# Causal mask added by VectorE inside the row maximum instead of by a TensorE product

## The chip, the cores and the metric

The kernel runs on the eight cores of one Trainium2 chip, cores 0 to 3 on one die and 4 to 7 on the other. Four sequences of 1024 rows and 512 columns are computed, two cores to a sequence. There is no exchange between cores. The metric is the device time of the slowest core, in microseconds (us), as the median of several runs.

## The reference, cut to what matters

Each sequence passes a Mamba block with an MLP (the first 80% of the time), and then the attention layer, the only part that the change touches:

```
Q, K, V  from layernorm(x) @ (Wa * column scales), 16 heads of 32 channels
scores = einsum('bhtd,bhsd->bhts', Q, K) / sqrt(32)
scores = where(causal, scores, finfo.min)
attn   = softmax(scores)
x      = x + (attn @ V, heads joined) @ Wp
```

So each query must see its own key and earlier ones only, in the softmax's maximum as well as in its exponents.

## The kernel before, in words

Everything here is in `stage45`. A core has 512 queries of its sequence in four slots of 128 rows. Slot i may see the first 256 * (i + 1) keys, since the two cores take alternate blocks of 128 rows. Heads go four at a time: ITS = 4 iterations of four heads (`hh`).

**Scores and maxima.** For each iteration there are 24 score products, s0 to s23, six to a head: slot 0 (256 keys), slot 1 (512), slot 2 in two pieces (512, then 256), slot 3 in two pieces (512, 512). `score` multiplies queries by keys into a PSUM bank with the queries on partitions (L2253). In the four of six pieces that reach the diagonal a second product follows (L2256): the identity times `mask_q`, 256 columns of bf16, which adds -1e30 where the key is hidden. `maximum` (L2138) then takes the row maximum of the bank on VectorE into `mx`. These scores serve for nothing else. In the first iteration six banks are used in turn (`FIRST_RING`), in later ones two: score n waits on `ring_free` until maximum n - 2 is done, and the maximum waits on `ring_ready` for its score. TensorE's queue and VectorE's are in program order, and the kernel writes that order out by hand.

**From maxima to exponents.** When the 24 maxima of an iteration are there, `join_maxima` (L2143) reduces them to 16 columns, `turn_maxima` (L2263) transposes them on TensorE, `split_maxima` (L2150, L2152) negates and splits them, and a DMA (`maxima`, L1932) writes them as two further rows of the query operand. `exponents` computes scores again, now with keys on partitions and the maxima subtracted within the product (L2275), with `mask_k` added by an identity product of 128 columns after each key block (L2277). ScalarE takes the exponential (L2075).

**Steps.** An iteration has six steps, `STEPS = [(0,), (1,), (2,), (3,), (4, 5), (6, 7)]`, one or two key blocks of 128 each, and in each step four exponents, one for each head. While iteration `it` takes its exponents, the scores of iteration `it + 1` are put between them: `COUNTS = [8, 7, 6, 3, 0, 0]` of them in the six steps. After each step `weigh` multiplies the probabilities of the step before by V (L2294). In step 2 `total` sums up probabilities of the iteration before (L2312). `turn_maxima` stands after `weigh` in step 4, so that the DMA of the maxima has step 5 for itself. GpSimd adds the probabilities of steps 1 to 3 (L2022), starting when the first `weigh` is done. In step 4 of iterations 1 to 3 VectorE takes a reciprocal for the iteration before (L2160).

**The first scores** (iteration 0) are put between the last V projections (L47 to L49, `WITH_V`), 5, 5, 5, 5 and 4 of them.

**Making the masks.** GpSimd makes `mask_q`, `mask_k` and the identity once, some 30 us before their first use, each with an increment of `made`.

Of the kernel before, what the change touches and what calls it, by code (L numbers as in the profile page):

```python
# [8 lines left out]
BF16 = mybir.dt.bfloat16  # L9
ALU = mybir.AluOpType  # L10
ACT = mybir.ActivationFunctionType
AX_X = mybir.AxisListType.X

P = 128
# [14 lines left out]
OWN = SEQ // PER_BATCH  # L29
HIDE = -1e30  # L30
LOWEST = -3e38
# [1706 lines left out]
def stage45(nc, d, persist):  # L1738
# [8 lines left out]
    QK = 3 * HD  # L1747
# [44 lines left out]
    with ExitStack() as ctx:  # L1792
# [42 lines left out]
        later_k = sb("later_k", [P, P])  # L1835
        mask_q = sb("mask_q", [P, 2, P], BF16)
        mask_k = sb("mask_k", [P, 2, P], BF16)
# [60 lines left out]
        with nc.Block() as block:  # L1898
# [69 lines left out]
            def _(pool):  # L1968
# [13 lines left out]
                nc.gpsimd.memset(ident_b[:, :], 0.0).then_inc(made, 1)  # L1982
                nc.gpsimd.memset(later_q[:, :], 0.0).then_inc(made, 1)
                nc.gpsimd.memset(later_k[:, :], 0.0).then_inc(made, 1)
# [11 lines left out]

                for mask, later in ((mask_q, later_q), (mask_k, later_k)):
                    nc.gpsimd.tensor_scalar(mask[:, 0], later[:, :], own[:, 0:1], None, ALU.mult).then_inc(made, 1)
                    nc.gpsimd.tensor_scalar(mask[:, 1], later[:, :], own[:, 1:2], hidden[:, :], ALU.mult, ALU.add).then_inc(made, 1)
# [85 lines left out]
            def _(dve):  # L2085
# [49 lines left out]
                def maximum(it, s, n):  # L2135
                    hh, slot, _, keys, part = SCORES[s]
                    dve.wait_ge(ring_ready, n + 1)
                    nc.vector.reduce_max(mx[:, hh, slot, part:part + 1], score_bank(it, n)[:, 0:keys], axis=AX_X).then_inc(ring_free, 1)  # L2138

# [80 lines left out]
            def _(pe):  # L2220
# [20 lines left out]
                def score(it, s, n):  # L2241
                    hh, slot, key, keys, _ = SCORES[s]
                    masked = key + keys == PAIR * (slot + 1)
                    if s == 0:
                        pe.wait_ge(qk_loaded[it], 96)
                    if it == 0 and s < 2:
                        pe.wait_ge(o_free[s], NQK // 4)
                    out = score_bank(it, n)
                    if it:
                        pe.wait_ge(ring_free, n + 1)  # L2250
                    elif n >= FIRST_RING:
                        pe.wait_ge(ring_free, n + 3 - FIRST_RING)
                    last = nc.tensor.matmul(out[:, 0:keys], q_st[it][0:QK, hh, P * slot:P * (slot + 1)],  # L2253
                                            k_st[it][0:QK, hh, key:key + keys], start=True, stop=not masked)
                    if masked:
                        last = nc.tensor.matmul(out[:, keys - PAIR:keys], ident_b[:, :],  # L2256
                                                mask_q[:, :, :].rearrange("p e k -> p (e k)"), start=False, stop=True)
                    last.then_inc(ring_ready, 1)

# [6 lines left out]
                def exponents(it, k, hh):  # L2266
# [4 lines left out]
                    if uses >= 4:  # L2271
                        pe.wait_ge(exp_done, uses - 3)
                    for blk in STEPS[k]:
                        cols = place(blk)
                        nc.tensor.matmul(e_ps[:, hh, cols], k_st[it][0:QK + 2, hh, P * blk:P * (blk + 1)],  # L2275
                                         q_st[it][0:QK + 2, hh, first_query(blk):OWN], start=True, stop=False)
                        last = nc.tensor.matmul(e_ps[:, hh, cols.start:cols.start + P], ident_b[:, :], mask_k[:, blk % 2, :],  # L2277
                                                start=False, stop=True)
                    last.then_inc(e_ready, 1)
# [199 lines left out]
```

## Time and profile before

| what | value |
|---|---|
| runs | 907.33, 908.68, 929.25 us |
| median | 908.68 us |
| profiled execution | 905.85 us |
| its slowest core (core 3), span | 904.1 us |
| spans of the eight cores | 888.2 to 904.1 us |
| TensorE busy | 792.1 us (88%), 3348 products |
| VectorE busy | 700.4 us (77%), 907 instructions |
| ScalarE busy | 449.7 us (50%) |
| GpSimd busy | 575.2 us (64%) |

The time is 905.85 us where the span of the slowest core is 904.1; 1.75 us lie outside the span. The stage of the change takes the last 194 us, from 710 us on. The iterations with scores, exponents and V products run from 787 us, with the first scores from 760 us. In rows, PE is TensorE, PEld its weight loads, DVE VectorE, ACT ScalarE, POOL GpSimd. In a timeline, each row starts with the instruction's start in us from the start of the span and its duration; "x3" are three of them drawn together.

### The profile page before, as it was taken

What the parts mean: (1) busy time and instruction counts of PE and PEld (TensorE: products, weight loads), DVE (VectorE), ACT (ScalarE), POOL (GpSimd) and SP (SyncE); (2) the same over time, 40 slices, a digit from 0 to 9 for tenths busy, and PEclk for the clock granted to TensorE, in tenths of its full rate; (3) what the DMA queues carried; (4) which work ended last, traced back from release to release, by engine and by line L of the source; (5) the groups of instructions that cost most, each with busy time, mean ns of one, the idle gap of its engine ahead of it and who ended that gap; (6) DMA issues with size and microseconds to landing.
All of it is one profiled execution on the core that took longest, in us unless ns stands there. A gap on an engine that the chain in (4) does not pass through costs nothing. (4 is left out here: it accounts for less than half of the span.)

```text
span 904.1 us, 10284 instructions; the slowest of 8 cores (888.2 to 904.1 us)
## 1 busy us (share of the span) xinstructions
PE 792.1 (88%) x3348; PEld 422.0 (47%) x3348; DVE 700.4 (77%) x907; ACT 449.7 (50%) x749; POOL 575.2 (64%) x448
## 2 busy tenths in 40 slices
PE   3798979999888788889899869899879897999898
PEld 2543424334322223222223237687658785655455
DVE  5889989989999899989999992556763561655765
ACT  4554565756755467656666625333343321244353
POOL 3167889979999788879888945043333570175253
PEclk9868859869855898989999979899999998999899
DMA  8322753554268550621701029525322459246001
GB/s 234 78 76 65 169 118 68 141 130 125 71 136 223 120 138 1 116 60 36 163 24 35 1 77 283 141 71 157 116 88 70 156 141 252 61 102 176 3 1 47
DMA packets 69029, 96.51 MB, mean 107 GB/s; under 512 B 7024, under 2 KB 29808, under 8 KB 68976
## 3 DMA queue, kind: packets, MB, share of 16 engines
q1 hardware_dynamic: 68976, 95.86, 41.1%
q8 instruction: 26, 0.43, 0.2%
q14 instruction: 27, 0.22, 0.1%
HBM read 67.20 MB, written 24.90 MB: 102 GB/s over the span
## 5 line engine op out<-in xcount | busy, mean ns | idle before, releaser
L508 POOL TENSOR_TENSOR s_hc<-s_h,s_C_in 128x512 f32<-128x512 f32 x256 | 323.9, 1287 | 71.7 <-DVE s_h L870 60.1
L708 ACT ACTIVATE s_dt_ps<-s_dt_ps,s_negA 128x512 f32<-128x512 f32 x256 | 167.7, 662 | 116.1 <-PE s_dt_ps L1044 111.7
L870 DVE TENSOR_TENSOR_SCAN s_h<-s_dt_ps,s_carry,s_dtxB 128x512 f32<-128x512 f32 x128 | 161.1, 1272 | 5.3 <-issue 4.0
L853 DVE TENSOR_TENSOR s_dtxB<-s_dtx_ps,s_B_in 128x512 f32<-128x512 f32 x224 | 150.3, 671 | 15.8 <-PE s_dtx_ps L1063 13.3
L1044 PE MATMUL s_dt_ps<-s_both_in,s_spread 64*128 64x512 f32 x252 | 142.5, 569 | 20.4 <-DVE s_h L870 20.3
L870 DVE TENSOR_TENSOR_SCAN s_h<-s_dt_ps,s_dtxB 128x512 f32<-128x512 f32 x128 | 155.3, 1213 | 2.7 <-issue 1.4
L1063 PE MATMUL s_dtx_ps<-s_both_in,s_spread 64*128 64x512 f32 x252 | 129.9, 546 | 22.5 <-DVE s_dtxB L853 22.1
L1063 PEld LDWEIGHTS s_dtx_ps<-s_both_in,s_spread 64*128 64x128 f32 x252 | 49.2, 210 | 150.9 <-issue 75.1
L1459 POOL TENSOR_TENSOR s_w_tail<-s_raw,s_w_head 128x1536 fp32r<-128x1536 f32 x13 | 46.1, 3544 | 95.5 <-ACT s_w_head L1349 95.5
L1071 PE MATMUL s_y_ps<-s_hc,s_gather 128*32 128x512 f32 x512 | 84.5, 738 | 5.1 <-POOL s_hc L508 5.1
L1044 PEld LDWEIGHTS s_dt_ps<-s_both_in,s_spread 64*128 64x128 f32 x252 | 52.4, 209 | 70.7 <-DVE s_h L870 66.4
L1110 PE MATMUL s_o_ps<-s_u,s_softplus 128*128 128x512 f32 x144 | 82.9, 658 | 2.8 <-DMA s_softplus<-up_w 1.9
L2022 POOL TENSOR_TENSOR s_row_sum<-s_row_sum,s_prob 128x384 f32<-128x384 f32 (+1 forms) x48 | 52.2, 1124 | 42.9 <-PE s_o_ps L2294 42.9
L2138 DVE TENSOR_REDUCE s_mx<-s_o_ps 128x1 f32<-128x512 f32 (+1 forms) x80 | 45.3, 595 | 36.3 <-PE s_o_ps L2256 31.6
L473 POOL TENSOR_TENSOR s_dtxB<-s_x_repeated,s_B_in 128x512 f32<-128x512 f32 x32 | 40.6, 1268 | 23.5 <-PE s_y_ps L1071 20.6
L47 PE MATMUL s_gu_ps<-x_head,s_w_head 128*128 128x512 f32 x104 | 42.8, 411 | 11.5 <-DVE s_gate_up_squares L1621 7.2
L47 PE MATMUL s_o_ps<-x_head,in_w_head 128*128 128x512 f32 x88 | 47.0, 534 | 4.2 <-DVE x_tail L809 3.3
L2275 PE MATMUL s_e_ps<-s_q_stack,s_k_stack 98*128 98x512 f32 (+3 forms) x128 | 41.9, 391 | 2.3 <-DMA s_q_stack<-s_nm_t 2.3
L2008 POOL MEMSET s_k_stack<- 2x4096 f32 x4 | 14.1, 3513 | 46.0 <-PE s_o_ps L49 45.8
L2253 PE MATMUL s_o_ps<-s_k_stack,s_q_stack 96*128 96x512 f32 (+1 forms) x80 | 35.5, 472 | 7.6 <-issue 5.2
L48 PE MATMUL s_gu_ps<-x_tail,s_w_head 128*128 128x512 f32 x104 | 41.9, 403 | 0.0
L49 PE MATMUL s_gu_ps<-x_head,s_w_tail 128*128 128x512 f32 x104 | 41.8, 402 | 0.0
(354 smaller groups left out, 1494.7 us busy)
## 6 DMA issues: line engine op xcount, KB each, us to landing
both_s<-s_parts SPq DMA_DIRECT2D x28, 256.0 KB, 3.7
s_both_in<-both_s SPq DMA_DIRECT2D x28, 256.0 KB, 7.2
s_C_in<-C_s SPq DMA_DIRECT2D x28, 256.0 KB, 8.6
s_k_stack<-k_s SPq DMA_DIRECT2D x12, 512.0 KB, 7.6
k_s<-s_kq_out SPq DMA_DIRECT2D x8, 512.0 KB, 4.7
s_raw<-gate_w SPq DMA_DIRECT2D x13, 256.0 KB, 3.9
s_raw<-up_w SPq DMA_DIRECT2D x13, 256.0 KB, 4.4
s_raw<-down_w SPq DMA_DIRECT2D x13, 256.0 KB, 4.5
```

The source lines that it names most:

```text
L47: nc.tensor.matmul(out, w_head, x_head, start=first, stop=False)
L508: nc.gpsimd.tensor_tensor(hc[:, w % 8], h[:, w % 8], C_in[:, it % 2, v % 4], ALU.mult).then_inc(multiplied, 1)
L708: nc.scalar.activation(decay(w), decay(w), ACT.Exp, scale=negA[:, i:i + 1]).then_inc(exp_done, 1)
L853: nc.vector.tensor_tensor(dtxB[:, w % BRING], dtx_ps[:, POSITION[w] % 2], B_in[:, it % 2], ALU.mult).then_inc(b_done, 1)
L870: nc.vector.tensor_tensor_scan(h[:, w % 8], decay(w), dtxB[:, w % BRING], start, ALU.mult, ALU.add).then_inc(scanned, 1)
L1044: nc.tensor.matmul(decay(w), spread[0:64, q], both_in[0:64, u, r, :], start=True, stop=True).then_inc(dt_ready, 1)
L1063: nc.tensor.matmul(dtx_ps[:, n % 2], spread[64:P, q], both_in[64:P, u, r, :], start=True, stop=True).then_inc(dtx_ready, 1)
L1071: last = nc.tensor.matmul(y_ps[STATE * r:STATE * (r + 1), :], gather[:, q], hc[:, (GROUP * g + r) % 8], start=q == 0, stop=q == TILES // G ...
L1110: last = nc.tensor.matmul(o_ps[:, bank, :], weights_c, u2[:, c, :], start=c == 0, stop=c == NC - 1)
L1459: nc.gpsimd.tensor_tensor(tail, source, head.bitcast(F32), ALU.subtract).then_inc(w_ready, 1)
L2022: nc.gpsimd.tensor_tensor(acc, acc, prob[:, k % 2, hh, 0:width(blk)], ALU.add).then_inc(added, 1)
L2138: nc.vector.reduce_max(mx[:, hh, slot, part:part + 1], score_bank(it, n)[:, 0:keys], axis=AX_X).then_inc(ring_free, 1)
```

## The change

`maximum` is given the mask. For the four pieces of six that reach the diagonal it calls `tensor_tensor_reduce`, which adds `seen` to the scores, writes the sum back into the PSUM bank and gives the maximum of it as second output; for the other two it stays a plain reduction. `seen` is `mask_q` grown from 256 to 512 columns, with zeros in the first half, so that a piece of 512 keys is covered too. `score` loses its second product. In `exponents`, a step whose blocks are all 128 queries wide (only the last, blocks 6 and 7) has one mask product of 256 columns ahead of its two products, where there were two of 128 behind them.

```
-        mask_q = sb("mask_q", [P, 2, P], BF16)
+        mask_q = sb("mask_q", [P, 4, P], BF16)
+        seen = mask_q[:, :, :].rearrange("p e k -> p (e k)")
...
-                nc.gpsimd.memset(later_q[:, :], 0.0).then_inc(made, 1)
+                nc.gpsimd.memset(later_q[:, :], 0.0)
+                nc.gpsimd.memset(mask_q[:, 0:2], 0.0).then_inc(made, 1)
...
                 def maximum(it, s, n):
-                    hh, slot, _, keys, part = SCORES[s]
+                    hh, slot, key, keys, part = SCORES[s]
+                    scores, out = score_bank(it, n)[:, 0:keys], mx[:, hh, slot, part:part + 1]
+                    if it == 0 and s == 0:
+                        dve.wait_ge(made, 12)
                     dve.wait_ge(ring_ready, n + 1)
-                    nc.vector.reduce_max(mx[:, hh, slot, part:part + 1], score_bank(it, n)[:, 0:keys], axis=AX_X).then_inc(ring_free, 1)
+                    if key + keys == PAIR * (slot + 1):
+                        nc.vector.tensor_tensor_reduce(scores, scores, seen[:, 2 * PAIR - keys:2 * PAIR], 1.0, LOWEST,
+                                                       ALU.add, ALU.max, out).then_inc(ring_free, 1)
+                    else:
+                        nc.vector.reduce_max(out, scores, axis=AX_X).then_inc(ring_free, 1)
...
-                    last = nc.tensor.matmul(out[:, 0:keys], q_st[it][0:QK, hh, P * slot:P * (slot + 1)],
-                                            k_st[it][0:QK, hh, key:key + keys], start=True, stop=not masked)
-                    if masked:
-                        last = nc.tensor.matmul(out[:, keys - PAIR:keys], ident_b[:, :],
-                                                mask_q[:, :, :].rearrange("p e k -> p (e k)"), start=False, stop=True)
-                    last.then_inc(ring_ready, 1)
+                    nc.tensor.matmul(out[:, 0:keys], q_st[it][0:QK, hh, P * slot:P * (slot + 1)],
+                                     k_st[it][0:QK, hh, key:key + keys], start=True, stop=True).then_inc(ring_ready, 1)
...
+                    whole = all(width(blk) == P for blk in STEPS[k])
+                    if whole:
+                        nc.tensor.matmul(e_ps[:, hh, 0:len(STEPS[k]) * P], ident_b[:, :],
+                                         mask_k[:, :, :].rearrange("p b q -> p (b q)"), start=True, stop=False)
                     for blk in STEPS[k]:
                         cols = place(blk)
-                        nc.tensor.matmul(e_ps[:, hh, cols], k_st[it][0:QK + 2, hh, P * blk:P * (blk + 1)],
-                                         q_st[it][0:QK + 2, hh, first_query(blk):OWN], start=True, stop=False)
-                        last = nc.tensor.matmul(e_ps[:, hh, cols.start:cols.start + P], ident_b[:, :], mask_k[:, blk % 2, :],
-                                                start=False, stop=True)
+                        last = nc.tensor.matmul(e_ps[:, hh, cols], k_st[it][0:QK + 2, hh, P * blk:P * (blk + 1)],
+                                         q_st[it][0:QK + 2, hh, first_query(blk):OWN], start=not whole, stop=whole and blk == STEPS[k][-1])
+                        if not whole:
+                            last = nc.tensor.matmul(e_ps[:, hh, cols.start:cols.start + P], ident_b[:, :], mask_k[:, blk % 2, :],
+                                                    start=False, stop=True)
```

In the built program, VectorE's queue at the start of iteration 0 (the maxima of iteration 1, behind the splitting of the first maxima and the tail of `wp`) is before:

```order
687 L2152 SCALAR_TENSOR_TENSOR s_nm_t<-s_o_ps,s_nm_t 16x128
688 L2188 TENSOR_TENSOR s_o_tail<-s_wp,s_o_head 128x2048
689 L2138 TENSOR_REDUCE s_mx<-s_o_ps 128x1 x24
690 L2143 TENSOR_REDUCE s_nm<-s_mx 128x16
691 L2150 TENSOR_SCALAR s_nm_t<-s_o_ps 16x128
```

and with the change, the last head of the same 24 maxima and what follows:

```order
753 L2144 ISA s_o_ps,s_mx<-s_o_ps,s_mask_q 128x512
754 L2144 ISA s_mx 128x1
755 L2147 TENSOR_REDUCE s_mx<-s_o_ps 128x1
756 L2144 ISA s_o_ps,s_mx<-s_o_ps,s_mask_q 128x256
757 L2144 ISA s_mx 128x1
758 L2147 TENSOR_REDUCE s_mx<-s_o_ps 128x1
759 L2144 ISA s_o_ps,s_mx<-s_o_ps,s_mask_q 128x512
760 L2144 ISA s_mx 128x1
761 L2152 TENSOR_REDUCE s_nm<-s_mx 128x16
```

Each masked maximum is two instructions: one over the whole piece and one of a single column, which reads the maximum out. Each iteration has 16 of these pairs and 8 plain reductions where there were 24 reductions.

TensorE's queue at `turn_maxima` and step 5 of iteration 0 is before (two of four heads):

```order
1945 L2263 MATMUL s_o_ps<-ident,s_nm 128x128
1946 L2275 MATMUL s_e_ps<-s_q_stack_7689,s_k_stack_7685 128x128
1947 L2277 MATMUL s_e_ps<-s_mask_k,s_ident 128x128
1948 L2275 MATMUL s_e_ps<-s_q_stack_7689,s_k_stack_7685 128x128
1949 L2277 MATMUL s_e_ps<-s_mask_k,s_ident 128x128
```

and with the change:

```order
1911 L2267 MATMUL s_o_ps<-ident,s_nm 128x128
1912 L2279 MATMUL s_e_ps<-s_mask_k,s_ident 128x256
1913 L2283 MATMUL s_e_ps<-s_q_stack_7689,s_k_stack_7685 128x128 x2
1914 L2279 MATMUL s_e_ps<-s_mask_k,s_ident 128x256
1915 L2283 MATMUL s_e_ps<-s_q_stack_7689,s_k_stack_7685 128x128 x2
```

The two mask products of a head have become one ahead of its products; the transposition stands where it stood.

## Rows read from the trace of the kernel before

**Rows 1.** The cores: span in us and mean granted TensorE clock, slowest core.
```profile
core 3: 904.1 us, clock 0.892
```

**Rows 2.** VectorE by windows: length, busy us (instructions), granted clock, DMA share, GB/s.
```profile
766.00:782.00 16.00, 9.91 (x19) 1.00 0.32 95
...
787.90:797.53 9.63, 8.48 (x15) 1.00 0.92 201
797.53:802.06 4.53, 3.43 (x6) 1.00 0.46 94
802.06:807.80 5.74, 1.96 (x4) 1.00 0.01 3
...
809.00:836.00 27.00, 14.35 (x27) 1.00 0.66 167
...
841.80:847.00 5.20, 3.54 (x7) 0.50 0.00 2
```

**Rows 3.** VectorE's timeline, iteration 0; in brackets idle before, and its releaser.
```profile
790.21 1.72 DVE L2138 TENSOR_REDUCE s_mx<-s_o_ps 128x1 f32<-128x512 f32 x3 [0.26 <-PE s_o_ps L2253]
792.22 1.72 DVE L2138 TENSOR_REDUCE s_mx<-s_o_ps 128x1 f32<-128x512 f32 x3 [0.30 <-PE s_o_ps L2256]
794.10 1.74 DVE L2138 TENSOR_REDUCE s_mx<-s_o_ps 128x1 f32<-128x512 f32 x3 [0.16 <-PE s_o_ps L2253]
796.24 1.29 DVE L2138 TENSOR_REDUCE s_mx<-s_o_ps 128x1 f32<-128x512 f32 x2 [0.39 <-PE s_o_ps L2256]
```

**Rows 4.** TensorE's timeline: transpositions of the maxima, and the first exponents of iterations.
```profile
787.03 0.39 PE L2275 MATMUL s_e_ps<-s_q_stack,s_k_stack 98*128 98x512 f32 x1
...
807.86 0.33 PE L2263 MATMUL s_o_ps<-ident,s_nm 128*128 128x128 f32 x1
...
811.26 0.50 PE L2275 MATMUL s_e_ps<-s_q_stack,s_k_stack 98*128 98x512 f32 x1 [0.63 <-DMA s_q_stack<-s_nm_t]
...
838.93 0.49 PE L2275 MATMUL s_e_ps<-s_q_stack,s_k_stack 98*128 98x512 f32 x1 [1.03 <-DMA s_q_stack<-s_nm_t]
841.85 1.18 PE L2253 MATMUL s_o_ps<-s_k_stack,s_q_stack 96*128 96x512 f32 x2 [1.37 <-DVE s_mx L2138]
```

**Rows 5.** GpSimd's timeline, last iteration: its twelve additions.
```profile
875.23 14.19 POOL L2022 TENSOR_TENSOR s_row_sum<-s_row_sum,s_prob 128x512 f32<-128x512 f32 x12 [9.10 <-PE s_o_ps L2294]
```

**Rows 6.** Line L2256, the products removed: duration ns min/median/max, first and last start.
```profile
L2256 PE MATMUL s_o_ps<-s_mask_q,s_ident x56: 283/285/437, 760.6 to 862.0; 128*128 128x256 bf16 x56
...
L2256 PE MATMUL s_e_ps<-s_mask_q,s_ident x8: 283/284/437, 762.1 to 780.5; 128*128 128x256 bf16 x8
```

**Rows 7.** TensorE's timeline: V projections back to back at the full clock.
```profile
751.03 0.39 PE L48 MATMUL s_o_ps<-v_tail,in_w_head 128*128 128x512 f32 x1
751.26 0.39 PE L49 MATMUL s_o_ps<-v_head,in_w_tail 128*128 128x512 f32 x1
```

**Rows 8.** TensorE's and VectorE's timelines around the first scores.
```profile
760.23 0.55 PE L2253 MATMUL s_o_ps<-s_k_stack,s_q_stack 96*128 96x256 f32 x1 [5.18 <-issue]
...
782.50 0.33 PE L2263 MATMUL s_o_ps<-ident,s_nm 128*128 128x128 f32 x1 [1.70 <-DVE s_nm L2143]
...
780.00 2.22 DVE L2138 TENSOR_REDUCE s_mx<-s_e_ps 128x1 f32<-128x512 f32 x4 [1.66 <-PE s_e_ps L2253]
```

**Rows 9.** VectorE's instruction groups by shape: count | busy us, mean ns | idle before.
```profile
L870 DVE TENSOR_TENSOR_SCAN s_h<-s_dt_ps,s_dtxB 128x512 f32<-128x512 f32 x128 | 155.3, 1213 | 2.7 <-issue 1.4 <-DVE s_dtxB L853 1.1
L853 DVE TENSOR_TENSOR s_dtxB<-s_dtx_ps,s_B_in 128x512 f32<-128x512 f32 x224 | 150.3, 671 | 15.8 <-PE s_dtx_ps L1063 13.3 <-PE s_dtx_ps L1025 2.0
L2138 DVE TENSOR_REDUCE s_mx<-s_o_ps 128x1 f32<-128x512 f32 x52 | 34.7, 688 | 7.8 <-PE s_o_ps L2253 3.9 <-PE s_o_ps L2256 3.2
L2138 DVE TENSOR_REDUCE s_mx<-s_o_ps 128x1 f32<-128x256 f32 x28 | 11.8, 421 | 28.4 <-PE s_o_ps L2256 28.4
```

**Rows 10.** Timelines with small instructions: VectorE's at 712 us, ScalarE's at 319 us.
```profile
712.49 0.38 DVE L2091 BATCH_NORM_AGGREGATE s_moments<-s_stats 128x2 f32<-128x6 f32 x4
...
319.76 0.19 ACT L635 ACTIVATION_READ_ACCUMULATOR s_x_channels<-s_staged 128x1 f32 x1
319.86 1.23 ACT L708 ACTIVATE s_dt_ps<-s_dt_ps,s_negA 128x512 f32<-128x512 f32 x2
```

More of the change, by code:

```diff
@@ L1994, in _ @@
                 pool.wait_ge(made, 8)
-                for mask, later in ((mask_q, later_q), (mask_k, later_k)):
+                for mask, later in ((mask_q[:, 2:4], later_q), (mask_k, later_k)):
                     nc.gpsimd.tensor_scalar(mask[:, 0], later[:, :], own[:, 0:1], None, ALU.mult).then_inc(made, 1)
@@ L2242, in score @@
                     hh, slot, key, keys, _ = SCORES[s]
-                    masked = key + keys == PAIR * (slot + 1)
                     if s == 0:
```

## The prediction

> **What bounds the kernel now.** I read the list of cores first: core 3 is the slowest, with a span of 904.1 us and a clock of 0.892 [rows 1]. Then VectorE by windows over the attention stage [rows 2], because the change takes work from TensorE and gives it to VectorE: which of them is waited for must be read stretch by stretch, not from the 88% and 77% of the whole span.
>
> In the first two steps of iteration 0 (787.90 to 797.53) VectorE is busy for 8.48 of 9.63 us [rows 2]. Its timeline shows how: three or four maxima without a gap, then 0.26, 0.30, 0.16 and 0.39 us of waiting for a score [rows 3], a mean of 0.28. With two banks, the next score starts only when the maximum two before it has ended, and where the maximum in between is a short one (256 keys), VectorE is through with it before the score is ready. So the two engines hold each other: VectorE's time goes into the length one for one, and a score's latency counts at two of six maxima. In step 2 it is busy for 3.43 of 4.53 us, much the same. In steps 3 and 4 (802.06 to 807.80) it is busy for 1.96 of 5.74 [rows 2]: there TensorE is the bound.
>
> Next, TensorE around the transposition of the maxima [rows 4]. It is issued at 807.86, and the next iteration's first exponent at 811.26, after 0.63 us of idleness until the DMA of the maxima lands; an iteration later the same wait is 1.03 us. What TensorE does between (step 5 and one V product) is thus covered by the DMA. Iteration 2 has one thing more: VectorE, held by its reciprocal, frees a bank only at 841.85, TensorE having idled for 1.37 us, and from 841.80 to 847 the granted clock is 0.50, the level of 1.2 GHz, with TensorE busy all along. In the last iteration there are no scores, and GpSimd's twelve additions, 14.19 us from 875.23 [rows 5], end at 889.42, and the last sums need them: GpSimd bounds that piece.
>
> Last, the first scores, between the V projections: they start at 760.23, and from 766 to 782 VectorE is busy for 9.91 of 16 us [rows 8, 2]. TensorE is the bound, except at the end: four maxima take 2.22 us from 780.00, and the transposition waits 1.70 us for them [rows 8].
>
> **The change, part by part.** Two prices are needed.
>
> *A mask product.* 64 are removed, 56 + 8 [rows 6]. Their 285 ns are a latency; what one holds up is its columns. A product of 512 columns is issued every 0.23 us at the full clock [rows 7], so 256 columns cost 0.115.
>
> *A masked maximum over a plain one*, called e. It is the difference of two rows at best: a reduction of 512 takes 688 ns, and an operation of two operands with one in PSUM 671 [rows 9], so the first instruction of the pair should cost nothing more. The second, which reads out one column, has no row on VectorE. Four tiny ones take 0.38 us together [rows 10], so about 0.075 each if one is hidden in the next. ScalarE has the very pair: its read takes 0.19 us, and the next instruction starts 0.10 us after it [rows 10]. The low end is 0.06, the high end the whole 0.19 plus the 0.09 by which a reduction's 0.69 exceeds its spacing of 0.60 (two in 1.29 us [rows 3]), 0.28. I take **e = 0.12**, nearest to ScalarE's pair. Nothing shows VectorE writing back into PSUM; what that costs, if anything, lies in the same range.
>
> [...]
>
> [...]
>
> The places:
>
> (a) *First scores.* 16 masks go. The last two (in s20 to s23) lie behind VectorE's last maxima; 14 x 0.115 = -1.6 us. (Three of them run at 1.2 GHz, but if that stretch ends at the same moment as before, what they free is done again at that clock, so I count them at the full-clock price.) In the last four maxima two are masked: +2e = +0.24. Net -1.37. The transposition still waits for VectorE, 0.2 us more than 1.70, and nothing is late behind it.
>
> (b) *Iterations 0 and 1, steps 0 to 2*, 21 scores = 3.5 heads. A head has four masked maxima: two of 256 keys, whose e falls into the 0.28 us of waiting behind them, and two of 512, which add e each. One of the two waits is for a masked score, now 0.115 shorter. A head: 0.24 - 0.115 = +0.125, times 3.5 = +0.44. Step 3 is TensorE's, with two masked scores: -0.23. Together +0.21 for each iteration, +0.42 for two. The transposition is not made late: the last maxima and their joining are 1.96 us of work in the 5.74 ahead of it [rows 2].
>
> (c) *Iteration 2.* The start hangs on VectorE: +e = 0.12. In the 5.2 us at 1.2 GHz four masked scores, TensorE the bound: -0.46, counted as in (a). The rest of steps 1 and 2, 13 scores or 2.17 heads: +0.27. Step 3: -0.23. Net -0.30.
>
> (d) *One mask product for two in the last step*: 16 products and 16 weight loads fewer. Cover: the DMA of the maxima in iterations 0 to 2 (the wait of 0.6 to 1.0 us grows instead), GpSimd's additions in the last [rows 4, 5]. So nothing. The columns stay 256 to a head; only an instruction and its weight load go. Without the cover, even a whole mask of 128 columns for each of the 16 heads (0.23 / 4 us) would be 0.9 us in all.
>
> (e) *GpSimd's extra memset, VectorE's wait on `made`*: thirty us ahead of the first score; nothing. The queue of DMAs (SP) is not touched.
>
> Sum: -1.37 + 0.42 - 0.30 = **-1.25 us**. Against the profiled execution, 905.85 us, that is 904.6. The median of the runs is 2.83 us above that execution, so the median I expect is 908.68 - 1.25 = **907.4 us**. With e = 0.06 the sum is -2.5; with 0.28 it is +2.2.
>
> **The rivals.**
>
> *TensorE pays everywhere.* If the waits of VectorE are caused by TensorE's queue and not by the ring, all 64 masks come off the path: 64 x 0.115 = -7.4 us, 901.3. For it: the waits in [rows 3] are each for a score. Against: 8.48 of 9.63 us busy. Chance 0.12.
>
> *The masked maximum runs at half rate (slower).* The one operation of VectorE here that carries a result from element to element beside a second operand is the scan, 1213 ns for 512 columns against 671 for a plain operation of two operands [rows 9]. If the new operation is like it, e is (1213 - 688) / 1000 + 0.12 = 0.65 us for 512 keys and half of 0.525 plus 0.12 = 0.38 for 256, of which 0.28 is absorbed. A head: 1.30 + 0.20 - 0.115 = 1.4, times 3.5 = 4.8, less 0.23: +4.6 in each of two iterations, +2.7 in iteration 2, and -0.6 at the first scores: +11.3 us, 920.0. The point from which it decides: when e passes 0.28, VectorE's waits are used up and each further 0.1 costs 1.4 us an iteration. Half rate, or a fixed price of 0.5, gets there. Against: the plain maximum also carries a result and runs at 688. Chance 0.14.
>
> [...]
>
> *TensorE's clock.* With fewer columns and the same waits TensorE idles more at the turn of the iterations (0.63 us becomes about 0.9). Before, idling of 1.03 and 1.37 us close together stood ahead of the fall to 1.2 GHz, and the 5.2 us at it cost 2.6. One or two more such stretches turn -1.25 into +1.3 or +3.9 us, 910.0 or 912.6. Against: after the wait of 0.63 us at 811.26 the clock stayed at 1.00 to 836 [rows 2]. Chance 0.12.
>
> *The change isn't what it says.* The queue shows the 64 products gone and 128 instructions where 64 stood, so this one I drop, save for the second instruction, which is in e.
>
> **How the numbers follow.** Forecast (-2.5 to +2.2, median 905 to 911 with the scatter of 1.5 us between undisturbed runs): 0.62. TensorE pays: 0.12; half rate or a large fixed price: 0.14; clock: 0.12. The range **901 to 915** holds the first, second and fourth and the part of the third with e up to about 0.4; what is left out is under 2 in 10. A measurement of this kernel can tell about 2%, 18 us. Faster by that would need more than twice all mask products: 0.01. Slower would need half rate and a fixed price together: 0.04. Within: 0.95.
>
> **What would show it right or wrong.** Per masked maximum, the two rows of the new line: the first near 0.69 us for 512 columns (1.2 would be half rate), and the start of the one after the pair 0.7 us behind the pair's start where they run together. VectorE's busy time should rise by 64 small reads, 5 to 12 us. The stretch from iteration 0's first exponent (787.03) to its transposition, 20.8 us before [rows 4], should stay within 0.5 us; the first scores to their transposition, 22.3 us [rows 8], should shrink by 1.4. The waits for the maxima's DMA should grow by 0.2 to 0.4 us. The windows of clock 0.50 should be as many as before. It would be wrong if the first row of the pair were above 0.85 us, if the stretches of iterations 0 and 1 moved by over 1 us, or if one more stretch of half clock appeared.

## The result, and the profile after

The changed kernel takes **917.29 us** (median of 20 runs), where the kernel before took 907.18 in the runs beside them. The ratio is 1.0089, with an interval of 1.0056 to 1.0122, which is 5 to 11 us more. That is within 2%, but I had forecast 907.4 and a range up to 915, with a small gain. The comparisons leave out disturbed executions, and the profiled one of the changed kernel (928.06 us) is among these: its core 1 alone is long, and the mean clock of its eight cores, 0.873, is near the 0.878 of the executions compared.

The list of cores (span, mean granted clock of TensorE) shows what kind of loss it is:

```profile
core 1: 926.3 us, clock 0.841
...
core 5: 890.6 us, clock 0.898
...
die 0 (median of its cores): 904.8 us, clock 0.872
die 1 (median of its cores): 904.0 us, clock 0.877
```

The slowest core before had a clock of 0.892 [rows 1], and the dies 0.895 and 0.896. Now the core with the lowest clock is the longest, and the one with the highest the shortest. The same list for the kernel before:

```profile
die 0 (median of its cores): 898.5 us, clock 0.895
die 1 (median of its cores): 896.2 us, clock 0.896
```

**VectorE's side came as forecast.** The new lines by instruction on core 1 are below, with durations as minimum/median/maximum in ns. By shape the first instruction of a pair has a mean of 704 ns for 512 columns and 439 for 256 there, and the plain reduction of 512 one of 690; before, plain reductions had 688 and 421 ns [rows 9].

```profile
L2144 DVE DVE_READ_ACCUMULATOR2_ANT s_mx<- x64: 136/141/143, 763.5 to 885.2; 128x1 f32 x64
L2144 DVE CUSTOM_DVE_ANT_0 s_o_ps<-s_o_ps,s_mask_q x56: 423/577/730, 763.2 to 884.6; 128x256 f32<-128x256 f32 x28, 128x512 f32<-128x512 f32 x28
...
L2147 DVE TENSOR_REDUCE s_mx<-s_o_ps x24: 685/691/692, 789.1 to 884.0; 128x1 f32<-128x512 f32 x24
```

And VectorE's timeline where a pair and its successor run without a gap (start, duration):

```profile
788.36 0.73 DVE L2144 CUSTOM_DVE_ANT_0 s_o_ps<-s_o_ps,s_mask_q 128x512 f32<-128x512 f32 x1
789.01 0.14 DVE L2144 DVE_READ_ACCUMULATOR2_ANT s_mx<- 128x1 f32 x1
789.10 0.69 DVE L2147 TENSOR_REDUCE s_mx<-s_o_ps 128x1 f32<-128x512 f32 x1
789.71 0.42 DVE L2144 CUSTOM_DVE_ANT_0 s_o_ps<-s_o_ps,s_mask_q 128x256 f32<-128x256 f32 x1
```

From the pair's start to the next instruction it is 0.74 us, and from the plain reduction's start to the next 0.61. So e is 0.13 to 0.14 us (0.12 forecast), and there is no half rate. VectorE's busy time rose from 700.4 to 705.9 us.

**The time went to TensorE's clock.** TensorE by windows on core 6 (length, busy us, instructions, granted clock), which spans 898.9 us before and 900.3 after. Before:

```profile
792.00:802.00 10.00, 10.00 (x71) 1.00 0.17 33
802.00:812.00 10.00, 9.15 (x80) 1.00 0.60 123
812.00:822.00 10.00, 9.74 (x57) 1.00 1.05 269
822.00:832.00 10.00, 10.00 (x110) 1.00 0.17 60
832.00:842.00 10.00, 7.69 (x46) 0.69 0.01 2
842.00:852.00 10.00, 9.76 (x65) 0.97 0.00 0
```

and after:

```profile
792.00:802.00 10.00, 8.75 (x59) 0.89 0.54 118
802.00:812.00 10.00, 9.98 (x43) 0.50 1.05 268
812.00:822.00 10.00, 10.00 (x67) 0.59 0.18 66
822.00:832.00 10.00, 8.82 (x76) 1.00 0.01 3
832.00:842.00 10.00, 8.12 (x33) 0.60 0.00 0
842.00:852.00 10.00, 9.98 (x31) 0.50 0.01 2
```

A clock of 0.50 is what the prediction calls 1.2 GHz. V projections of 512 columns back to back start every 0.43 us at it, 1.2 columns a ns, and every 0.23 us at 1.00 [rows 7]. Core 3 of the kernel before, in the short stretch at the first scores:

```profile
762.79 0.63 PE L47 MATMUL s_o_ps<-v_head,in_w_head 128*128 128x512 f32 x1
763.22 0.63 PE L48 MATMUL s_o_ps<-v_tail,in_w_head 128*128 128x512 f32 x1
763.64 0.63 PE L49 MATMUL s_o_ps<-v_head,in_w_tail 128*128 128x512 f32 x1
```

Before, core 6 fell to a clock of 0.50 once among the iterations, for 7 us early in iteration 2. Now it is at it for 20 us in iteration 1 and for 20 in iteration 2. TensorE is busy all the while and gets through 31 to 43 instructions in 10 us. Its timeline at the new fall, core 6 (iteration 1 begins at 796.83):

```profile
796.83 0.50 PE L2283 MATMUL s_e_ps<-s_q_stack,s_k_stack 98*128 98x512 f32 x1 [0.94 <-DMA s_q_stack<-s_nm_t]
...
798.27 0.49 PE L2261 MATMUL s_o_ps<-s_k_stack,s_q_stack 96*128 96x512 f32 x1 [0.16 <-DVE s_mx L2144]
798.91 0.39 PE L2261 MATMUL s_o_ps<-s_k_stack,s_q_stack 96*128 96x256 f32 x1 [0.15 <-DVE s_mx L2144]
799.14 0.40 PE L2283 MATMUL s_e_ps<-s_q_stack,s_k_stack 98*128 98x512 f32 x1
...
799.54 1.19 PE L2261 MATMUL s_o_ps<-s_k_stack,s_q_stack 96*128 96x512 f32 x2
800.53 0.63 PE L2283 MATMUL s_e_ps<-s_q_stack,s_k_stack 98*128 98x512 f32 x1
```

The longest wait ahead of the fall is 0.94 us, and two of 0.16 and 0.15 us for banks of the ring follow. Then the same exponent product that took 0.40 us takes 0.63. Waits of 0.15 to 0.94 us stand ahead of the fall; that they alone bring it about is not shown, and e11 below speaks against it.

The clock in windows of 1 us on all eight cores, over the three iterations that have scores, shows how general this is. Before, no core falls in iteration 0 or 1, and all fall 1 to 3 us after iteration 2 begins, six of them for 6 to 7 us and two for 13 to 14. After, **every core has a new stretch** in iteration 0 or 1, of 6 to 34 us (the longest of each core), which begins 2 to 7 us into the iteration, and that of iteration 2 lasts 13 to 24 us. From 700 us on, a core spends a mean of 16.7 us at a clock of 0.50 before and 53.4 after.

What a stretch costs shows from an iteration's first exponent to its transposition. On core 6, iteration 0, at the full clock, takes 20.4 us (772.99 to 793.38), 0.5 less than before; iteration 1, with its 20 us at a clock of 0.50, takes 30.2 (796.83 to 827.01), where the same iteration at the full clock takes 23.4 on cores 0 and 5. From the first exponent of iteration 0 to that of iteration 3, the mean of the eight cores rose from 82.9 to 93.8 us, by 10.9 (by 9.6 without core 1). The mean span of the two profiled executions rose by 9.8 (by 7.4 without core 1).

### The profile page after: what moved, and what is told of

The parts are those of the page before. It is cut to its first block and busy times, and to the rows that moved or that the text cites. A ratio compares the mean times of both kernels' runs of the same rounds, so it can differ in the third digit from the quotient of the medians.

```text
span 926.3 us, 10190 instructions; the slowest of 8 cores (890.6 to 926.3 us)
## 1 busy us (share of the span) xinstructions
PE 821.9 (89%) x3268; PEld 441.7 (48%) x3268; DVE 705.9 (76%) x971; ACT 449.1 (48%) x749; POOL 575.4 (62%) x449
## 5 line engine op out<-in xcount | busy, mean ns | idle before, releaser
L1044 PE MATMUL s_dt_ps<-s_both_in,s_spread 64*128 64x512 f32 x252 | 140.1, 559 | 20.6 <-DVE s_h L870 20.4
L1063 PE MATMUL s_dtx_ps<-s_both_in,s_spread 64*128 64x512 f32 x252 | 128.0, 538 | 22.5 <-DVE s_dtxB L853 22.0
L2144 DVE CUSTOM_DVE_ANT_0 s_o_ps<-s_o_ps,s_mask_q 128x256 f32<-128x256 f32 (+1 forms) x56 | 31.1, 571 | 45.4 <-PE s_o_ps L2261 45.3
L2261 PE MATMUL s_o_ps<-s_k_stack,s_q_stack 96*128 96x512 f32 (+1 forms) x80 | 43.3, 598 | 9.7 <-issue 6.5
L2283 PE MATMUL s_e_ps<-s_q_stack,s_k_stack 98*128 98x512 f32 (+3 forms) x128 | 48.2, 446 | 2.4 <-DMA s_q_stack<-s_nm_t 2.4
L47 PE MATMUL s_gu_ps<-x_head,s_w_head 128*128 128x512 f32 x104 | 45.9, 441 | 4.4 <-DVE s_gate_up_squares L1621 3.4
L2077 ACT ACTIVATE s_prob<-s_e_ps 128x384 f32<-128x384 f32 (+1 forms) x48 | 23.7, 531 | 46.8 <-PE s_e_ps L2286 46.8
L48 PE MATMUL s_gu_ps<-x_tail,s_w_head 128*128 128x512 f32 x104 | 45.2, 435 | 0.0
L49 PE MATMUL s_gu_ps<-x_head,s_w_tail 128*128 128x512 f32 x104 | 45.1, 434 | 0.0
```

The lines of the kernel that those rows point to most:

```text
L47: nc.tensor.matmul(out, w_head, x_head, start=first, stop=False)
L48: nc.tensor.matmul(out, w_head, x_tail, start=False, stop=False)
L1044: nc.tensor.matmul(decay(w), spread[0:64, q], both_in[0:64, u, r, :], start=True, stop=True).then_inc(dt_ready, 1)
L1063: nc.tensor.matmul(dtx_ps[:, n % 2], spread[64:P, q], both_in[64:P, u, r, :], start=True, stop=True).then_inc(dtx_ready, 1)
L2283: last = nc.tensor.matmul(e_ps[:, hh, cols], k_st[it][0:QK + 2, hh, P * blk:P * (blk + 1)], q_st[it][0:QK + 2, hh, first_query(blk):OWN], ...
```

## The experiments

Theory **C**: without the mask products TensorE falls to a clock of 0.50 more often and stays there longer. Rival **V**: VectorE's longer maxima cost the time, and the clock only follows. Rival **L**: the merged mask of the last step does it. Within C, **C1** and **C2** say where it matters that products are missing, and how much. "Clock" is the mean granted clock over the cores and the executions compared. The last column is the mean time of a core at a clock of 0.50 from 700 us on, in the one profiled execution; it includes up to about 1 us behind the last instruction, and time at a granted clock of 0.81, which two cores of e9 and two of e11 show, is counted as 0.38 of its length.

| kernel | median us | ratio to before, interval | clock | us at 0.50 |
|---|---|---|---|---|
| before | 907.03 to 907.81 | 1 | 0.895 | 16.7 |
| the change | 917.29 | 1.0089 [1.0056, 1.0122] | 0.878 | 53.4 |
| e1 VectorE's part alone | 908.58 | 1.0018 [0.9999, 1.0037] | 0.895 | 19.3 |
| e2 TensorE's part alone | 915.37 | 1.0079 [1.0049, 1.0108] | 0.884 | 41.4 |
| e3 change, last step as before | 914.63 | 1.0072 [1.0046, 1.0098] | 0.882 | 39.0 |
| e5 change, 64 products put back elsewhere | 905.92 | 0.9982 [0.9965, 0.9999] | 0.895 | 25.2 |
| e6 change, 32 in steps 0 and 1 | 906.28 | 1.0004 [0.9974, 1.0035] | 0.891 | 26.4 |
| e7 change, 32 in steps 2 and 3 | 910.29 | 1.0024 [0.9994, 1.0055] | 0.888 | 32.5 |
| e11 e2 with the 64 of e5 | 905.95 | 0.9986 [0.9965, 1.0008] | 0.893 | 30.0 |
| e8 e5, and the wait of iteration 2 filled | 904.55 | 0.9970 [0.9942, 0.9998] | 0.899 | 8.8 |
| e13 change, that wait alone filled | 914.41 | 1.0095 [1.0060, 1.0129] | 0.885 | 36.3 |
| e9 before, that wait filled | 903.37 | 0.9966 [0.9933, 0.9999] | 0.898 | 20.3 |
| e10 e8, wait ahead of the first score filled | 904.28 | 0.9977 [0.9951, 1.0002] | 0.900 | 14.1 |
| e12 e9, the same wait filled | 904.19 | 0.9964 [0.9939, 0.9988] | 0.901 | 9.6 |

### The two halves: e1 and e2

e1 keeps VectorE's masked maxima and gives TensorE all its mask products back, so the mask is added twice:

```
-                                     k_st[it][0:QK, hh, key:key + keys], start=True, stop=True).then_inc(ring_ready, 1)
+                                            k_st[it][0:QK, hh, key:key + keys], start=True, stop=not masked)
+                    if masked:
+                        last = nc.tensor.matmul(out[:, keys - PAIR:keys], ident_b[:, :],
+                                                seen[:, PAIR:2 * PAIR], start=False, stop=True)
+                    last.then_inc(ring_ready, 1)
...
-                    whole = all(width(blk) == P for blk in STEPS[k])
+                    whole = False
```

> VectorE's half of the change alone: the masked maximum of two instructions stays, and TensorE keeps all its mask products, in the scores and in the last step. (The mask is added twice, which hides the same keys.) Theory C, the clock: the change is slower because TensorE, relieved of its mask products in the score steps, falls to 1.2 GHz for longer. Then the mean clock of the cores returns from about 0.87 to about 0.895 as before, and what is left is the price of the masked maximum, e = 0.14 us by the trace of after, some +3 us over before. Theory V, VectorE: the longer maxima hold the ring of two banks and cost the whole 8 us by themselves. Then this kernel is at +8 or more.

e2 is the changed kernel with a plain reduction for every maximum. Its masks are zeros, so no key is hidden:

```
-HIDE = -1e30
+HIDE = 0.0
...
-                    if key + keys == PAIR * (slot + 1):
+                    if False:
```

> TensorE's half alone: 64 mask products gone and one for two in the last step, and plain reductions on VectorE. (The masks hold zeros, so nothing is hidden; every remaining product and operation has its old shape.) Theory C: the clock falls as in the changed kernel, to about 0.87 to 0.88, and the kernel is no faster than before, likely 2 to 6 us slower, though both engines have less or the same to do. Theory V: with e gone, it is faster than before by 3 to 7 us and the clock is not much lower.

e1 costs 0.2%, at most 0.4, about half of the 3 us expected, with the clock of the kernel before. e2 only takes work away, and is 0.8% slower, nearly the whole loss, and slower than the 2 to 6 us expected. Windows of TensorE on core 2 of e1:

```profile
800.00:810.00 10.00, 9.01 (x80) 1.00 0.62 130
810.00:820.00 10.00, 9.69 (x61) 1.00 1.04 276
820.00:830.00 10.00, 10.00 (x106) 1.00 0.13 47
```

and on core 2 of e2:

```profile
800.00:810.00 10.00, 8.91 (x62) 0.80 0.70 148
810.00:820.00 10.00, 10.00 (x31) 0.50 1.05 293
820.00:830.00 10.00, 10.00 (x75) 0.67 0.03 9
```

Iteration 1 begins at 804.2 and at 803.2, and the DMA share is much the same; only e2's clock falls. In iterations 0 and 1 no core of e1 falls, and six of e2's eight do, for 20 to 31 us. V falls: with VectorE's longer maxima alone nothing happens to the clock, and with shorter ones it falls. e1 also gives e's price in place: at the full clock, iterations 0 and 1 last 21.3 and 24.2 us where they lasted 20.8 to 21.0 and 23.8 to 23.9, so 0.3 to 0.5 us each.

### The last step: e3

```
-                    whole = all(width(blk) == P for blk in STEPS[k])
+                    whole = False
```

> The changed kernel with two mask products of 128 columns for each head in the last step again. Theories C and V both say within 1.5 us of the changed kernel, about +8 over before, clock about 0.87. A third theory, L: the missing products of the last step, just ahead of the wait for the maxima's DMA, are what lets the clock fall; then it is back near +3 and 0.89.

Its interval overlaps that of the change and lies wholly above 1, its clock is 0.882, and six of eight cores fall in iteration 0 or 1. L falls as the cause of the loss. The traces settle one thing more. With the last step as before, the wait for the DMA of the maxima ahead of iteration 1 is no longer than it was (0.61 to 0.73 us), and behind it the clock falls all the same on three cores, here on core 1 at 801.4:

```profile
799.13 0.49 PE L2283 MATMUL s_e_ps<-s_q_stack,s_k_stack 98*128 98x512 f32 x1 [0.61 <-DMA s_q_stack<-s_nm_t]
...
800.00:810.00 10.00, 9.62 (x40) 0.57 1.03 213
```

So the fall doesn't need the longer wait. Whether the merged mask adds some 1 or 2 us by the clock stays open: 1.0072 and 1.0089 can't be told apart.

### The products put back elsewhere: e5, e11

If C holds, products that compute nothing will do as well. e5 adds one of 256 columns, as long as a removed one, ahead of each exponent in steps 0 to 3. It writes into the bank that the exponent then starts anew, so no result depends on it:

```
+                    if k < 4:
+                        nc.tensor.matmul(e_ps[:, hh, 0:PAIR], ident_b[:, :],
+                                         mask_k[:, :, :].rearrange("p b q -> p (b q)"), start=True, stop=True)
```

> The changed kernel with a filler: in steps 0 to 3 each exponent begins with an identity product of 256 bf16 columns into its own bank, which the next product overwrites. 64 fillers, as many columns as the removed mask products, but none of them between a score and its maximum. Theory C: the half-speed stretches go back to what they were before, and the time to between -2 and +3 us of before. Theory V: the fillers only add work to TensorE, so +8 us or more.

The whole loss is gone: 905.92 us. Core 4's windows, TensorE, with iteration 1 from 803.9:

```profile
800.00:810.00 10.00, 8.61 (x76) 1.00 0.64 134
810.00:820.00 10.00, 9.76 (x56) 1.00 1.04 280
820.00:830.00 10.00, 10.00 (x112) 1.00 0.11 38
830.00:840.00 10.00, 7.00 (x46) 0.82 0.02 3
840.00:850.00 10.00, 10.00 (x35) 0.50 0.00 0
```

Two cores fall in iteration 0 or 1, for 7 us each. Iteration 2's stretch stays, at 13 to 14 us, where six cores of the kernel before had 6 to 7. The added products aren't free: iterations 0 and 1 take 21.1 and 24.0 us against 20.4 and 23.4 in the change where it keeps the full clock, and this is far less than a fall costs.

e11 is e2 with the same products (masks are zeros again):

> TensorE's half alone with all 64 fillers (masks of zeros, plain reductions, as in the run of TensorE's half). It differs from the changed kernel with fillers only by the price of the masked maxima, 64 x e, at a clock that is kept up. The prediction's sum for e = 0.14 puts that price at about 3 us, so -4 against before where the changed kernel with fillers stood at -1.6. If the waits of VectorE absorb it all, -1 to -2. Theory C also says: without the fillers this kernel was at +7, with them it is at or below the kernel before, clock about 0.895.

It is e5 without e, and takes the same time, 905.95 to 905.92. In the trace iterations 0 and 1 are 0.4 us shorter each (20.7 and 23.6 against 21.1 and 24.0), so e costs about 0.8 us over these two, too little for these intervals. That is less than the 3 us expected for e in all.

e2 and e11 also tell the waits from the products. Ahead of iteration 1 TensorE waits about as long for the maxima (0.90 to 0.95 us, where the iteration before kept the clock), and in the next 3 us both have one wait for a bank, of 0.09 to 0.10 us, as the kernel before had. e2's core 2 just ahead of its fall at 806.1 (iteration 1 from 803.2):

```profile
796.00:806.00 10.00, 8.91 (x73) 1.00 0.28 65
```

and e11's core 1 in the same place, and after it (iteration 1 from 808.4):

```profile
808.32 0.28 PE L2278 MATMUL s_e_ps<-s_mask_k,s_ident 128*128 128x256 bf16 x1 [0.91 <-DMA s_q_stack<-s_nm_t]
...
801.00:811.00 10.00, 8.99 (x77) 1.00 0.29 63
810.00:820.00 10.00, 9.44 (x61) 1.00 1.03 211
```

The busy share of these ten us, 8.91 and 8.99, hardly tells them apart. In iterations 0 and 1 six cores of e2 fall to a clock of 0.50, and one of e11, for 7 us. (Its cores 4 and 5 stand at 0.81 over long stretches from 814 us on; what that is stays open.)

### Where they must stand: e6, e7

e6 has `if k < 2:`, e7 `if k in (2, 3):`, 32 products each.

> The changed kernel with the fillers in steps 0 and 1 alone, 32 of 256 columns. Question: where does TensorE's missing work let the clock fall. Theory C1: in the score steps where the ring of two banks paces TensorE (steps 0 and 1), the mask products had filled waits. Then these fillers cost nothing and bring back most: -2 to +2 us against before, clock above 0.89. Theory C2: it is the columns of the whole iteration that count. Then half the fillers bring back about half: +3 to +5 us, clock about 0.885.

> The changed kernel with the fillers in steps 2 and 3 alone, 32 of 256 columns. Theory C1: little comes back, +5 to +8 us against before, and the clock stays near 0.88, as steps 0 and 1 are as thin as in the changed kernel. Theory C2: about half comes back, +3 to +5 us, clock 0.885, the same as with the early ones.

By time alone both win back most of it, and the intervals overlap; e7, at about 2 us over before, is better than either C1 or C2 had it. The traces tell them apart. Of e6's eight cores one falls in iteration 0 or 1, for 7 us; of e7's all eight do, for 3 to 11 us. Core 1 of e6, iteration 1 from 802.7:

```profile
800.00:810.00 10.00, 8.46 (x69) 1.00 0.75 163
810.00:820.00 10.00, 9.85 (x69) 1.00 1.00 287
```

and core 1 of e7, iteration 1 from 805.6:

```profile
800.00:810.00 10.00, 8.66 (x64) 1.00 0.45 102
810.00:820.00 10.00, 9.76 (x42) 0.53 1.03 251
820.00:830.00 10.00, 9.99 (x89) 0.96 0.28 100
```

Products in the first two steps keep the clock from falling on seven of the eight cores. Products in steps 2 and 3 come after the fall, which stands 4 to 7 us into the iteration on all but one core, while its first two steps last 10 to 11. With them the clock is back after 3 to 11 us where the change has 6 to 34, which C1 had left out.

### The stretch that was there before: e8, e13, e9

The fall in iteration 2 comes with TensorE's wait for VectorE's reciprocal (3.33 us from 836.01 on core 3), 1.37 us up to 841.85 [rows 4]: on core 3 the clock is down from 840.9, half a us into the wait, to 847.7. e8 puts five products of 512 columns into it, on top of e5:

```
+                                if it == 2 and s == 2:
+                                    pe.wait_ge(exp_done, 4 * NSTEP * it - 1)
+                                    for _ in range(5):
+                                        nc.tensor.matmul(e_ps[:, 2, :], ident_b[:, :], seen[:, :], start=True, stop=True)
```

> The changed kernel with all 64 fillers and five more products of 512 columns in iteration 2, ahead of score s2, where TensorE waits 1.9 to 2.0 us for VectorE's reciprocal and maxima. All kernels so far have a half-speed stretch of 7 to 14 us there. If that stretch comes from this wait, it goes or shrinks, mean clock above 0.90, and the time falls to 2 to 5 us below the kernel before. If it does not hang on this wait, the time is that of the kernel with fillers, -1.6, and the stretch is still there.

e13 has these in the changed kernel, without e5's:

> The changed kernel without fillers in the steps, with the five products of 512 columns ahead of s2 in iteration 2 alone. That took 4 us off before (-3.4 in the ratio of 0.9966). Theory C1: the long half-speed stretches of iterations 0 and 1 are caused by the thin score steps and remain; only what lies behind s2 of iteration 2 goes, so +3 to +6 us against before, clock about 0.885. If instead the wait at iteration 2 were the seat of the whole loss, it is back at 0 or below.

e9 has ten of 256 columns there in the kernel before, which has no wider mask:

> The kernel before with ten products of 256 columns in iteration 2 ahead of score s2, where it waits 1.4 us. If that wait causes the half-speed stretch behind it, the stretch goes or shrinks and the time falls by 1 to 4 us; if not, it stays within 1 us of before.

TensorE's timeline on core 4 of e8, at that wait:

```profile
835.65 0.28 PE L2278 MATMUL s_e_ps<-s_mask_k,s_ident 128*128 128x256 bf16 x1 [0.95 <-DMA s_q_stack<-s_nm_t]
...
837.13 1.03 PE L2369 MATMUL s_e_ps<-s_mask_q,s_ident 128*128 128x512 bf16 x4
838.98 0.49 PE L2261 MATMUL s_o_ps<-s_k_stack,s_q_stack 96*128 96x512 f32 x1 [0.83 <-DVE s_mx L2144]
```

(One of the five has no record.) Of a wait of 1.91 us (e5, core 4) 0.83 is left, and the windows of the same core are all at the full clock:

```profile
830.00:840.00 10.00, 8.02 (x65) 1.00 0.01 3
840.00:850.00 10.00, 9.48 (x62) 1.00 0.00 0
850.00:860.00 10.00, 10.00 (x93) 1.00 0.01 2
```

No core of e8 or e9 falls to 0.50 in any of the three iterations. Iteration 2 from first exponent to transposition takes 24.8 to 25.4 us in e9, where it took 26.3 to 29.3. Against the kernel before this is 0.3%, 3 us, with both intervals just under 1 (0.9998 and 0.9999). e9's 20.3 us in the table hold two cores with 43 and 44 us, whose clock stood at 0.81 up to 807 us instead; the other six have a mean of 12.4. e13 shows that this wait isn't what the change suffers from: it stays at 1.0095, above the 3 to 6 us expected, since six of its eight cores still fall in iteration 0 or 1. In iteration 2 filling the wait doesn't keep the clock either when products are missing from the steps: seven of the eight cores of e13 fall 5 to 7 us into it, for 10 to 20 us.

### The start: e10, e12

The wait ahead of the first score, 5.18 us [rows 8], comes with a short stretch at a clock of 0.50 too (759.0 to 765.8 on core 3). e12 is e9 with 16 products of 256 columns in it, e10 is e8 with eight of 512:

```
+                    if it == 0 and s == 0:
+                        pe.wait_ge(o_free[0], NQK // 4)
+                        for _ in range(16):
+                            nc.tensor.matmul(s_ps[:, 0, 0:PAIR], ident_b[:, :], mask_q[:, :, :].rearrange("p e k -> p (e k)"), start=True, stop=True)
```

> The kernel before with the ten products at the wait of iteration 2 and sixteen more of 256 columns, about 1.9 us, in the wait of 1.9 to 5.2 us ahead of the very first score. If the short half-speed stretch behind that wait shrinks, another 0.5 to 1.5 us go and the kernel is at -4 to -5; if the waits are still long enough without them, it stays at -3.4; if the fillers outlast the wait on the slowest core, it is slower by up to 1.

> The changed kernel with fillers in steps 0 to 3, the five at the wait of iteration 2, and eight of 512 columns in the wait ahead of the first score. The same question as for the kernel before: -3 us without them; -4 to -4.5 if the stretch behind the first wait shrinks, -3 if not.

Neither differs from its partner (904.19 against 903.37, 904.28 against 904.55). e12's interval, 0.9939 to 0.9988, is the clearest of those below 1, but that the start's products have a part in it isn't shown.

The two traces also bound what e8 and e9 seemed to show. The products in the wait of iteration 2 are the same, and yet three cores of e12 and two of e10 fall in that iteration, about 6 us into it and for 10 us, and three others of e10 fall in iteration 1, for 7. Core 1 of e12, iteration 2 from 834.7:

```profile
840.00:850.00 10.00, 9.98 (x47) 0.54 0.00 0
```

That iteration takes 29.3 us on the three cores of e12 and 25.7 on the other five. So filling the wait removes the early fall, 1 to 3 us into the iteration, on every core, and not always a later one.

### All profiled executions together

Over the 14 kernels of the table, the mean span of the eight cores goes with the mean us at a clock of 0.50: a fitted line rises by 0.24 us per us, with a correlation of 0.91. The change's 36.7 further us come to 8.8 us by it, and it lost 9.8 in the profiled execution and about 8 by the ratio. The line is a fit to one execution each, its kernels differ in work too, by a few us at most, and it supports the account without showing a cause by itself.

## Why the prediction was wrong

**The clock: this step failed.** The sum priced every mask product taken off by its columns at the full clock, 0.115 us, and took the granted clock of each stretch as given. The rival that let the clock move had the right mechanism and, roughly, the right place: the falls come 2 to 7 us after an iteration begins. Two things in it were wrong. Its size: "one or two more such stretches" at 2.6 us each. There was at least one more on every core, of 6 to 34 us instead of 5.2 (the old one, 6.8 us long on core 3, was itself read too short), and the old one grew as well; one new stretch of 20 us cost 6.8 (30.2 against 23.4). And its chance of 0.12, which rested on "after the wait of 0.63 us at 811.26 the clock stayed at 1.00 to 836" [rows 2]. That row was read from a kernel whose first steps still had the mask products. e1 shows that the clock holds there when they are kept, and e6 that others in their place hold it too, on seven of eight cores. The change removed them, so the row was no evidence for the kernel after. Even with the whole chance on this rival its upper time, 912.6, would have been under the 917.3 measured.

**Where it trusted a wait.** I had put the danger into waits growing from 0.63 to 0.9 us. They did grow (0.94), but they don't decide: in e3 they are 0.61 to 0.73 us and the clock falls right behind them on three cores; in e11 they are 0.90 to 0.95 and one core falls to 0.50 where six of e2 do with the same waits. The products among the waits decide. How many are needed, and why, stays open.

**e, right.** 0.12 forecast, 0.14 measured from the rows. The read doesn't cost its full length: 0.141 us long, it delays the next instruction by 0.09 of it (789.01 to 789.10), and the rest of e is the first instruction's own 0.04.

**Half rate, rightly refused.** 512 columns take 0.69 to 0.73 us, with the scores in PSUM and the mask as bf16. Half rate was put at 1.2, like the scan's 1213 ns [rows 9]. The rate isn't halved.

**(a) The first scores** were forecast 1.4 us shorter. From the first score to the transposition it is now 18.1 to 20.9 us over the cores, where it was 19.7 to 22.3: 1.4 less on core 3, 1.6 in the mean, 0.4 to 2.6 over the cores, whose short stretches at a clock of 0.50 differ. Right in the mean. The transposition waits 2.02 us where it was 1.70, 0.3 more and not 0.2.

**(b) Iterations 0 and 1** were forecast at +0.21 each. Where the clock holds they are 20.4 to 20.5 and 23.4, that is 0.4 to 0.5 us *shorter*. So the sign was wrong, within the "0.5 us" that I had allowed. e1 tells which part: e costs 0.3 to 0.5 us an iteration in place, where I had 3.5 heads of 0.24, 0.84 us; and from e1 to the change at the full clock it is 0.9 and 0.8 us (21.3 to 20.4, 24.2 to 23.4), where I had 3.5 x 0.115 + 0.23 = 0.63 for the masks. Where the clock falls, both moved by over 1 us, my own sign of being wrong: on core 3, which was read before, they are 22.1 and 29.2 us where they were 20.8 and 23.9.

**(c) Iteration 2** was forecast 0.30 shorter. It takes 29.7 to 32.9 us where it took 26.3 to 29.3, with its stretch at a clock of 0.50 grown to 13 to 24 us. The term held that stretch at its old length, which is the same step that failed.

**(d) The last step's merged mask** brought nothing to be seen (e3), and the wait for the DMA of the maxima ahead of iteration 1 grew from 0.6 to between 0.90 and 0.95 us, as forecast (0.2 to 0.4 more). Ahead of iteration 2 it did not grow: 1.03 to 1.71 us over the cores before, 0.90 to 0.94 after. The last iteration takes the same 34.5 to 34.9 us from its first exponent to the end in both kernels, as GpSimd's bound had it (its twelve additions take 14.19 us in both).

**What would show it wrong** named "one more stretch of half clock", and that is what the trace shows.

## What to carry to other kernels

A TensorE product that waits behind another engine anyway isn't free to remove: it may be what keeps the clock up (e2: 80 fewer, clock 0.884 for 0.895, time 0.8% up). Before taking work off TensorE in a stretch where it already has small waits, look whether the clock has fallen anywhere near such a pattern (here [rows 2], 841.80 to 847.00), and price the change at both levels of the clock: a stretch of 20 us at a clock of 0.50 costs 7 us (core 6, iteration 1), sixty times one product. Where a stretch does fall, products that compute nothing, put into the wait at its start, are a cheap test. Here they also gave 3 us without any change to the work (e9), though a later fall came back on three of eight cores in e12, so look at the clock of every core again after adding them.

## What the runs showed of the hardware

The granted clock fell to 0.50 with no wait above 0.94 us in the 13 us ahead of it (core 6, TensorE busy for 5.55 of the last 6.80 us), and it stayed there for 20 us with TensorE busy for all but 0.02 of 802 to 822. At a clock of 0.50 the instructions are longer (0.63 us for 0.40) and fill the waits, so busy time *rises* while work slows: 792.1 us for 3348 products before, 821.9 us for 3268 after, each on its slowest core. So a busy share doesn't show a fall; the granted clock and the count of instructions per window do (core 6, ten us from the sixth of iteration 1: busy for 9.98 us after and 9.74 before, clock 0.50 and 1.00, 43 instructions and 57). Identity products of bf16 whose results nobody reads kept the clock up much as the mask products had: in iteration 0 or 1 no core fell before, eight did with the change, and two with e5's products.
